# Preparation and node tables in one block of a graph network kernel, with the ranks of edges computed in two places

## Chip, cores and metric
The kernel runs on one core of a Trainium2 chip. The metric is the device time of one execution in microseconds; lower is better.

## The reference
A graph layer and a layer of experts are added to 1250 nodes of width 512:

```python
h = layernorm(x)
kv_in = concat([h[src], edge_attr], -1)              # 20000 edges, 512 + 128 wide
k, v, q = mlp_k(kv_in), mlp_v(kv_in), mlp_q(h)       # mlp: W1, layernorm, relu, W2
logits = sum(q[dst] * k, -1) / sqrt(32)              # 16 heads of 32
alpha = softmax of logits over the edges of one dst
out = segment_sum(alpha * v, dst)
x = x + mlp_no(concat([out, h])) + h
x = x + top1_expert_ffn(layernorm(x)) * its_probability   # 8 experts, 512 -> 256 -> 512
```

`src` and `dst` are integer inputs of 20000 elements. The kernel gives each edge a place ordered by `dst`: its rank.

## The kernel before
The kernel is five blocks, one after the other, with a barrier of all engines between two: `prepare_weights`, `node_tables`, `edges`, `node_output`, `experts`. Weights and activations are split in a high part and a low part (float32r), and a product of the first layer or of the edges' second layer is three matmul passes (high x high, low x high, high x low) that add up in PSUM.

`prepare_weights` loads x as one transfer and the first-layer weights of q, k and v, takes the mean over columns from each weight row (`less_mean`: DVE for q, ACT for k and v, L205 and L270), writes high and low parts (L218, L240, L246), computes the layernorm statistics of x, and turns the edge indices from rows to columns. The destination rows go to DRAM (`dst_rows`).

`node_tables` loops over 10 tiles of 125 nodes (n = 0 to 9). In a tile: DVE normalises x to h (L641), PE turns h (L767), ACT copies it twice (`hT_hi`, `hT`), DVE makes `hT_lo`, PE does the first layers of q and k (L784, 12 matmuls each), the second layer of q of the tile before (L792), then the first layer of v, turns h of the next tile and the normalised query of this one. ACT and DVE do the query's layernorm, add biases and store tables of k, v and q for the gathers of `edges`. h's and the query's turn share the PSUM bank `pT`.

`class Ranks` works in the same loop. A node number is split as 32 * high + low. One-hots of both are made for each of the 160 edge tiles (125 edges each; 16 tiles form a group, 10 groups). PE counts edges by (high, low, tile) (L509), ACT copies the counts (L491), DVE scans them over all tiles (L437), PE adds the totals of the smaller high parts. To look up the base of an edge's node, PE turns the one-hot of the high part for four tiles at a time (L523), ACT copies the result (L498, two buffers), PE multiplies it with the base in fp32 (L542), and DVE picks the column by the low one-hot (L451, L454). The rank inside a tile is one DVE operation for each tile (L466), a comparison of the tile's destinations with a row of them that POOL loads 40 times (`drow`, L400), masked by `earlier`, and summed. `finish` (L475 to L485) adds base and rank (`place_i`) and computes where each node's sum is scattered (`sum_i`, only for the first edge of a node in a tile).

The tables of the module say in which tile n a group is handled; these are written by hand:

```python
ONE_HOTS = [(0, 1, 2), (3, 4, 5), (6, 7, 8), (9,), (), (), (), (), (), ()]
COUNTS = [(), (0, 1, 2), (3, 4, 5), (6, 7, 8), (9,), (), (), (), (), ()]
SCAN, BASE = 4, 5
LOOKUPS = [NONE] * 6 + [((0,), (1,), ()), ((2,), (3,), (4,)), ((5,), (6,), ()), ((7,), (8,), (9,))]
```

`edges` handles 40 supertiles of 4 edge tiles, twice: once for the keys, once for the values, in a software pipeline. `step(t, at, ...)` is called for t = 0 to 3 in each iteration, and `at(d)` is the supertile d iterations ahead. Per tile: PE turns the edge features (L1599), multiplies with the edge rows of W1 (L1590 to L1592), DVE adds the gathered table row (L1381), ACT and DVE do the layernorm (`invert_roots`, L1397), PE turns the result (L1607), ACT makes `hid` and its high part (L1255, L1263), DVE makes the low part (L1410, `split_hidden`, two halves a supertile), and PE does the second layer, 12 matmuls a tile (L1620 to L1622). SP loads features `ef` (L1026), source indices (L1066), and in the values' iterations `drow` of the supertile for `compare`; POOL gathers table rows (L1144). `between` lies between keys and values: the maximum for each node, exponentials, and parts of h for the output network on PE. At the start of `edges` SP loads the column vectors and the first `ef`, ACT and DVE split the second-layer weights (L1363, L1572).

## Time and profile before

| | |
|---|---|
| median of 3 runs | 2148.91 us (2143.18 to 2152.24) |
| profiled execution, its own time | 2157.74 us |
| its span | 2156.0 us |
| PE busy | 1890.1 us, 88% |
| PE weight load | 1455.7 us, 68% |
| DVE busy | 1427.7 us, 66% |
| ACT busy | 1158.7 us, 54% |
| POOL busy | 1209.5 us, 56% |
| mean granted TensorE clock | 0.934 |
| DMA | 306.09 MB, 142 GB/s |

The shares are averages over stages with different limits, so each stage is read by itself, through a window. "PEclk" is the granted TensorE clock as a share of full speed. "Idle before" in a group is the time in which the engine did nothing ahead of these instructions, with what ended it. The two executions differ by chance within about 0.3%, and the profiled one is 8.8 us above the median.

### The profile page before, as it was taken

Reading aid. Unit: us, or ns where it says so; the run is one execution under the profiler, and the core shown is the slowest. Engines: PE = TensorE matmul, PEld = TensorE weight load, DVE = VectorE, ACT = ScalarE, POOL = GpSimd, SP = SyncE. Lnnn points to the kernel's source line nnn. Section 1 sums busy time; section 2 is a strip of 40 time slices with the busy share of each in tenths; the row PEclk is TensorE's granted clock in tenths of the full one; section 3 lists DMA queues with packets and bytes.
Section 4 is the critical chain, followed back from the end, with each engine's and each line's share of the span. In section 5 each row is a group of like instructions: output and inputs, shape, how many; then the busy total and the mean of one; then the engine's idle time right before and its main releaser. Section 6 shows DMA issues by size and latency. Waiting matters only on the chain. (4 is left out here: it accounts for less than half of the span.)

```text
span 2156.0 us, 35503 instructions
## 1 busy us (share of the span) xinstructions
PE 1890.1 (88%) x8866; PEld 1455.7 (68%) x8866; DVE 1427.7 (66%) x3316; ACT 1158.7 (54%) x2207; POOL 1209.5 (56%) x1098
## 2 busy tenths in 40 slices
PE   0678994999999999999799999999999999478592
PEld 0456663788888888888358888788887878335361
DVE  3767554677777777777567777777777777257422
ACT  2342222666666666668246677676666666234220
POOL 0000112677777777777228788788887786433121
PEclk9987785999999999999899999999999999789697
DMA  5422333755555655655447777777777778545133
GB/s 145 152 75 84 90 102 91 227 170 153 176 172 152 173 175 152 173 176 157 152 109 133 146 150 144 131 144 146 147 146 150 140 137 200 108 139 171 49 118 120
DMA packets 207414, 306.09 MB, mean 142 GB/s; under 512 B 60207, under 2 KB 117775, under 8 KB 206963
## 3 DMA queue, kind: packets, MB, share of 16 engines
q0 software_dynamic: 77840, 194.90, 38.8%
q1 hardware_dynamic: 126003, 105.52, 17.3%
q10 hardware_dynamic: 3504, 4.88, 0.7%
q8 instruction: 29, 0.48, 0.1%
q14 instruction: 38, 0.31, 0.0%
HBM read 217.83 MB, written 86.89 MB: 141 GB/s over the span
## 5 line engine op out<-in xcount | busy, mean ns | idle before, releaser
L1620 PE MATMUL edges_pL<-edges_w_hi,edges_hid_hi 128*128 128x512 f32 x1280 | 529.2, 413 | 7.0 <-DVE edges_hid_lo L1410 6.9
L1622 PE MATMUL edges_pL<-edges_w_hi,edges_hid_lo 128*128 128x512 f32 x1280 | 508.2, 397 | 0.0
L1621 PE MATMUL edges_pL<-edges_w_lo,edges_hid_hi 128*128 128x512 f32 x1280 | 507.1, 396 | 0.0
L1178 POOL DMA_INDIRECT sums<-edges_wide,edges_out_at x160 | 271.6, 1697 | 78.7 <-issue 36.5
L1620 PEld LDWEIGHTS edges_pL<-edges_w_hi,edges_hid_hi 128*128 128x128 f32 x1280 | 241.6, 189 | 58.3 <-DVE edges_hid_lo L1410 9.4
L1622 PEld LDWEIGHTS edges_pL<-edges_w_hi,edges_hid_lo 128*128 128x128 f32 x1280 | 241.8, 189 | 58.1
L1621 PEld LDWEIGHTS edges_pL<-edges_w_lo,edges_hid_hi 128*128 128x128 f32 x1280 | 243.0, 190 | 47.9
L1410 DVE TENSOR_TENSOR edges_hid_lo<-edges_hid,edges_hid_hi 128x1024 fp32r<-128x1024 f32 x160 | 196.0, 1225 | 102.8 <-ACT edges_hid_hi L1263 102.1
L1381 DVE TENSOR_TENSOR edges_first<-edges_pF,edges_table 128x512 f32<-128x512 f32 x320 | 218.5, 683 | 30.8 <-PE edges_pF L1592 12.3
L1233 ACT ACTIVATE edges_square<-edges_first 128x512 bf16<-128x512 f32 x320 | 199.3, 623 | 52.1 <-DVE edges_first L1381 51.0
L1144 POOL DMA_INDIRECT edges_table<-first_layer_k,edges_src_at x160 | 187.4, 1171 | 69.6 <-issue 54.2
L1158 POOL DMA_INDIRECT edges_expo<-expo,edges_side_at x160 | 161.6, 1010 | 102.3 <-DMA expo<-late_room 53.8
L1144 POOL DMA_INDIRECT edges_table<-first_layer_v,edges_src_at x160 | 174.1, 1088 | 48.7 <-issue 46.0
L1255 ACT ACTIVATE edges_hid<-edges_pH,edges_be_col_k,edges_g_col_k 128x512 f32<-128x512 f32 x160 | 124.5, 779 | 139.6 <-PE edges_pH L1607 139.2
L1607 PE MATMUL edges_pH<-keep_ident,edges_first 128*128 128x128 f32 x1280 | 194.6, 275 | 2.6 <-DVE edges_first L1403 2.2
L1185 POOL DMA_INDIRECT logits<-edges_out,edges_out_at x160 | 159.1, 995 | 57.4 <-issue 41.2
L1607 PEld LDWEIGHTS edges_pH<-keep_ident,edges_first 128*128 128x128 f32 x1280 | 155.6, 141 | 41.6 <-DVE edges_first L1403 5.6
L1263 ACT ACTIVATE edges_hid_hi<-edges_hid 128x1024 fp32r<-128x1024 f32 x160 | 167.4, 1046 | 0.1
L400 POOL DMA_DIRECT2D node_drow<-dst_rows x40 | 21.7, 544 | 241.6 <-DVE node_same L466 241.6
L1271 ACT ACTIVATE edges_wide_r<-edges_weighted 128x512 fp32r<-128x512 f32 x160 | 100.9, 631 | 97.8 <-DVE edges_weighted L1460 93.7
L1286 ACT ACTIVATE edges_wide<-edges_pS 128x544 f32<-128x544 f32 x160 | 99.3, 621 | 67.7 <-PE edges_pS L1636 64.6
L1468 DVE TENSOR_TENSOR edges_wide_r<-edges_weighted,edges_wide_r 128x512 fp32r<-128x512 f32 x160 | 109.7, 685 | 20.5 <-ACT edges_wide_r L1271 18.9
(393 smaller groups left out, 3603.6 us busy)
## 6 DMA issues: line engine op xcount, KB each, us to landing
edges_ef<-in_edge_attr SPq DMA_DIRECT2D x80, 250.0 KB
tokens<-edges_weighted SPq DMA_DIRECT2D x40, 260.0 KB
node_drow<-dst_rows POOLq DMA_DIRECT2D x40, 256.0 KB, 3.6
edges_drow<-dst_rows SPq DMA_DIRECT2D x40, 256.0 KB, 6.8
sums<-node_zero SPq DMA_DIRECT2D x2, 2992.0 KB
outp_sums<-sums SPq DMA_DIRECT2D x20, 265.6 KB
expert_out<-ffn_y SPq DMA_DIRECT2D x17, 256.0 KB
late_room<-in_L_ffn_W SPq DMA_DIRECT2D x8, 512.0 KB, 12.0
```

The lines of the kernel that those rows point to most:

```text
L1144: pool.indirect_dma_start(out=table[s][:, t, :], out_offset=None, in_=dram.table["kv".index(net)], in_offset=bass.IndirectOffsetOnAxis(ap= ...
L1158: pool.indirect_dma_start(out=expo[s][:, t, :] if net == "v" else query[s][:, t, 0:Q_W], out_offset=None, in_=dram.expo if net == "v" else ...
L1178: pool.indirect_dma_start(out=dram.sums[t % SUM_TABLES], out_offset=where, in_=sum_out[:, t, :], in_offset=None, compute_op=ALU.add).then_ ...
L1185: pool.indirect_dma_start(out=dram.logits, out_offset=where, in_=out[s][:, t, :], in_offset=None).then_inc(out_done[t], 16)
L1233: act.activation(square[:, :], first[s][:, t, :], ACT.Square, scale=D ** -0.5, accum_out=sumsq[s][:, t:t + 1])\
L1263: act.activation(hid_hi[s][:, chunks, :], hid[:, chunks, :], ACT.Copy).then_inc(hid_hi_ready, 1)
L1381: dve.tensor_tensor(first[s][:, t, :], bank[:, :], table[s][:, t, :], ALU.add).then_inc(first_ready, 1)
L1410: dve.tensor_tensor(hid_lo[s][:, chunks, :], hid[:, chunks, :], hid_hi[s][:, chunks, :], ALU.subtract)\
L1607: mm = pe.transpose(pH[c % 2][:, t * P:(t + 1) * P], first[s][:, t, c * P:(c + 1) * P], keep.ident[:, :])
L1620: pe.matmul(pL[t % 2][:, :], hi, w2_hi[:, c, :], start=(c == 0), stop=False)
L1621: pe.matmul(pL[t % 2][:, :], hi, w2_lo[:, c, :], start=False, stop=False)
L1622: mm = pe.matmul(pL[t % 2][:, :], lo, w2_hi[:, c, :], start=False, stop=(c == KC - 1))
```

## The change
`prepare_weights` and `node_tables` become one block, `prepare`. In it:

- x comes as 10 transfers, two tiles ahead of q's weights; the edge rows of W1 of k and v come apart.
- All means and centred high parts are made by ACT (`centre`); DVE makes low parts.
- The one-hots are made ahead of the node tiles. The high part comes from multiplying, adding and subtracting a rounding constant; both are compared as bfloat16. All counts are taken ahead of the tiles, and copied with contiguous writes ("h l t" order) and strided reads.
- The scan is in tile 0, the totals in tile 1. The base is rounded to bfloat16 by ACT (`base_rounded`, tile 1), its rest is made by DVE (`base_rest`, tile 2), and a look-up is two bfloat16 matmuls. The turned one-hots are bfloat16, and go through one PSUM bank. Look-ups are spread over tiles 3 to 9.
- `hT_hi` and `hT_lo` have two buffers, h and the query are turned into banks of their own, and v's first layer lies between the two turns.
- The first two `ef` transfers of `edges` are issued by SP at the end of this block. The column vectors of `edges` go to ACT's queue, the constants of POOL behind the gathers of supertile 1.
- The ranks inside a tile go to the keys' iterations of `edges` (`rank`, four a supertile), with `places` between `invert_roots` and the second half of `split_hidden`; SP loads `drow` there too, and the keys' `out_at` waits for `places`. `place_sums` computes `sum_i` in `between`. PE does two parts of h, in place of four, ahead of turning the ends.

```diff
-    ONE_HOTS = [(0, 1, 2), (3, 4, 5), (6, 7, 8), (9,), (), (), (), (), (), ()]
-    COUNTS = [(), (0, 1, 2), (3, 4, 5), (6, 7, 8), (9,), (), (), (), (), ()]
...
-    LOOKUPS = [NONE] * 6 + [((0,), (1,), ()), ((2,), (3,), (4,)), ((5,), (6,), ()), ((7,), (8,), (9,))]
-    IN_TILE = [NONE] * 6 + [((0,), (1,), ()), ((2,), (3,), (4,)), ((5,), (6,), ()), ((7,), (8,), (9,))]
...
+        self.base_hi = self.counts
+        self.room = [m.sb("room", [P, LOW * EDGE_TILES + 1]), m.sb("room_b", [P, LOW * EDGE_TILES], BF16)]
+        self.base = self.room[0][0:HIGH, :]
+        self.base_lo = self.room[1][0:HIGH, :].rearrange("h (l t) -> h l t", l=LOW)
...
+        self.turned = [m.sb(f"turned{b}", [HIGH, self.TURN, EDGE_ROWS], BF16) for b in range(2)]
...
+        high, dst = self.high_no[:, :], self.keep.dst_f[:, :]
+        link(dve.tensor_scalar(high, dst, 1.0 / self.LOW, -0.5 * (self.LOW - 1) / self.LOW, ALU.mult, ALU.add))
+        link(dve.tensor_scalar(high, high, self.ROUNDING, None, ALU.add))
+        link(dve.tensor_scalar(high, high, -self.ROUNDING, None, ALU.add))
+        link(dve.tensor_copy(self.high_b[:, :], high))
+        link(dve.scalar_tensor_tensor(out=self.low_b[:, :], in0=high, scalar=-float(self.LOW), in1=dst, op0=ALU.mult, op1=ALU.add))
...
+    def base_rest(self, dve):
+        dve.wait_ge(self.hi_ready, 1)
+        flat = "h l t -> h (l t)"
+        dve.scalar_tensor_tensor(out=self.base_lo[:, :, :].rearrange(flat), in0=self.base[:, 0:self.LOW * EDGE_TILES],
+                                 scalar=self.start[:, 0:1], in1=self.base_hi[:, :, :].rearrange(flat),
+                                 op0=ALU.add, op1=ALU.subtract).then_inc(self.lo_ready, 1)
...
-        act.activation(self.counts[:, :, self.group(g)].rearrange("h l t -> h t l"),
-                       self.pB[g % 2][0:self.HIGH, :].rearrange("h (t l) -> h t l", l=self.LOW), ACT.Copy).then_inc(self.counts_ready, 1)
+        act.activation(self.counts[:, :, self.group(g)],
+                       self.pC[g % 2][0:self.HIGH, :].rearrange("h (t l) -> h l t", l=self.LOW), ACT.Copy).then_inc(self.counts_ready, 1)
...
+    def base_rounded(self, act):
+        act.wait_ge(self.base_ready, 1)
+        act.wait_ge(self.start_ready, 1)
+        act.activation(self.base_hi[:, :, :].rearrange("h l t -> h (l t)"), self.base[:, 0:self.LOW * EDGE_TILES], ACT.Identity,
+                       bias=self.start[:, 0:1]).then_inc(self.hi_ready, 1)
...
+            pe.wait_ge(self.turn_ready, k + 1)
             if k + 1 < self.GROUPS * self.TURNS:
                 self.turn(pe, k + 1)
-            pe.wait_ge(self.turn_ready, k + 1)
             for t in range(self.TURN):
-                at = (k - first) * self.TURN + t
-                pe.matmul(self.pL[0:EDGE_ROWS, at * self.LOW:(at + 1) * self.LOW], self.turned[k % 2][:, t, :],
-                          base[:, :, k * self.TURN + t], start=True, stop=True).then_inc(self.looked, 1)
+                at = ((k - first) * self.TURN + t) * self.LOW
+                to = self.pL[0:EDGE_ROWS, at:at + self.LOW]
+                pe.matmul(to, self.turned[k % 2][:, t, :], self.base_hi[:, :, k * self.TURN + t], start=True, stop=False)
+                mm = pe.matmul(to, self.turned[k % 2][:, t, :], self.base_lo[:, :, k * self.TURN + t], start=False, stop=True)
+            mm.then_inc(self.looked, 1)
...
+        LOOKUPS = [(), (), (), (0,), (1,), (2,), (3, 4), (5,), (6, 7), (8, 9)]
+        ZERO_AT = (5, 7)
...
+            for n in range(2):
+                load_x(n)
+            load_w1("q")
+            for n in range(2, EARLY):
+                load_x(n)
+            sp.wait_ge(rows_ready, 2)
+            for half in range(2):
+                sp.dma_start(dram.dst_rows[half * HALF:(half + 1) * HALF, :], rows[:, half, 1, :]).then_inc(rows_stored, 16)
+            load_w1("k")
+            for n in range(EARLY, T):
+                load_x(n)
+            load_w1("v")
...
+            sp.wait_ge(keep.ef_cleared, 2)
+            for s in range(2):
+                sp.dma_start(keep.ef[s][0:EDGE_ROWS, :, :],
+                             w["edge_attr_128"][s * SUPER * EDGE_ROWS:(s + 1) * SUPER * EDGE_ROWS, :]
+                             .rearrange("(t p) f -> p t f", t=SUPER)).then_inc(keep.ef_in[s], 16)
             store_query(T - 1)
...
+            for g in range(EARLY):
+                ranks.copy_counts(act, g)
+            act.wait_ge(small_in, 7 * 16)
+            centre("q")
+            roots(0)
+            for g in range(EARLY, Ranks.GROUPS):
+                ranks.copy_counts(act, g)
+            copy_hT(0)
+            centre("k")
+            roots(1)
+            centre("v")
+            for n in range(T):
+                squares(n)
+                for g in LOOKUPS[n]:
+                    for k in range(g * Ranks.TURNS + (g > 0), (g + 1) * Ranks.TURNS + (g + 1 < Ranks.GROUPS)):
+                        ranks.copy_turned(act, k)
+                if n + 1 < T:
+                    copy_hT(n + 1)
+                copy_qT(n)
+                if n == 1:
+                    ranks.base_rounded(act)
...
+                if n == 0:
+                    split_rest("v")
+                    split_edge_rest("v")
+                    for net in nets:
+                        dve.wait_ge(split[net], 1)
+                if n:
+                    finish_query(n - 1)
+                if n == 0:
+                    ranks.scan(dve)
+                if n == 1:
+                    ranks.take_start(dve)
+                if n == 2:
+                    ranks.base_rest(dve)
+                for g in LOOKUPS[n]:
+                    if g == 0:
+                        dve.wait_ge(rows_stored, 32)
+                    ranks.pick(dve, g)
+                take_row(n, "v")
+                if n == 0:
+                    link(dve.scalar_tensor_tensor(out=keep.x_shift[:, :], in0=mv[:, :, 0], scalar=-1.0, in1=rstd[:, :],
+                                                  op0=ALU.mult, op1=ALU.mult))
+                    link(dve.tensor_scalar(keep.x_scale[:, :], rstd[:, :], 1.0, None, ALU.add))
...
+            for g in range(Ranks.GROUPS):
+                ranks.count_group(pe, g)
             turn_h(0)
             for n in range(T):
+                first_layer(n, "q")
                 if n:
                     second_layer(n - 1)
+                first_layer(n, "k")
+                if n == 1:
                     ranks.add_totals(pe)
+                for g in LOOKUPS[n]:
                     ranks.look_up(pe, g)
                 if n + 1 < T:
                     turn_h(n + 1)
+                if n == 0:
+                    pe.wait_ge(rows_taken, 1)
+                first_layer(n, "v")
+                turn_query(n)
             second_layer(T - 1)
...
+                if net == "k":
+                    awaits(sp, in_ranked, SUPER * (j - 1))
+                elif isinstance(i, int) and j < 2:
+                    sp.wait_ge(in_ranked, SUPER * (SUPERS - 1 + j))
+                else:
+                    awaits(sp, equal_ready, SUPER * (j - 1))
...
+                if net == "k":
+                    sp.wait_ge(places_ready, SUPER * (2 * i + s + 1))
+                else:
+                    sp.wait_ge(sums_placed, 1)
...
+                    if is_supertile(at(3), 1):
+                        constants()
...
+                dve.scalar_tensor_tensor(out=equal[s][:, t, :], in0=drow[s][:, t, :], scalar=dcol[s][:, t:t + 1], in1=earlier[:, :],
+                                         op0=ALU.is_equal, op1=ALU.mult, accum_out=rank_of[s][:, t:t + 1]).then_inc(in_ranked, 1)
...
+            def places(i, s, net):
+                j = 2 * i + s
+                tiles = bass.ds(j * SUPER, SUPER)
+                dve.wait_ge(in_ranked, SUPER * (j + 1))
+                dve.tensor_copy(keep.in_rank[:, tiles], rank_of[s][:, :]).then_inc(ranks_ready, 1)
+                dve.tensor_tensor(keep.place_i[0:EDGE_ROWS, tiles], keep.found[0:EDGE_ROWS, tiles], rank_of[s][0:EDGE_ROWS, :], ALU.add)\
+                   .then_inc(places_ready, SUPER)
...
+            def place_sums():
...
+                link(dve.tensor_copy(fill, fill_i))
+                link(dve.tensor_scalar(leader, keep.in_rank[:, :], 0.0, None, ALU.is_equal))
+                link(dve.tensor_scalar(other, keep.dst_f[:, :], float(NODES), None, ALU.is_lt))
+                link(dve.tensor_tensor(leader, leader, other, ALU.mult))
+                link(dve.tensor_tensor(other, keep.dst_f[:, :], fill, ALU.subtract))
+                link(dve.tensor_tensor(other, other, leader, ALU.mult))
+                link(dve.tensor_tensor(other, other, fill, ALU.add))
+                link(dve.tensor_copy(keep.sum_i, other))
+                dve.sem_inc(sums_placed, 1)
...
+                    each_of("k", rank, at(1), 0)
                 if t == 2:
                     each_of("v", split_expo, at(0))
                     each_of("v", compare, at(1), 1)
+                    each_of("k", rank, at(1), 1)
                     each_of("v", compare, at(1), 2)
+                    each_of("k", rank, at(1), 2)
                     each(split_hidden, at(1), 0)
                 if t == 3:
                     each_of("v", compare, at(1), 3)
+                    each_of("k", rank, at(1), 3)
                     each(invert_roots, at(2))
+                    each_of("k", places, at(1))
                     each(split_hidden, at(1), 1)
...
-                for n in range(4):
+                for n in range(2):
...
-                part_of_h(4)
+                part_of_h(2)
```

## Rows read from the trace of the kernel before

**Rows 1.** Windows: stretch, length, busy us (count) per engine, PEclk, DMA share, GB/s
```profile
0.00:64.00 64.00, 0.77 (x4) 0.55 (x4) 27.15 (x64) 16.77 (x37) 1.51 (x10) 1.00 0.47 122
164.40:180.30 15.90, 14.74 (x58) 10.18 (x55) 14.58 (x15) 3.49 (x9) 0.00 (x0) 0.89 0.12 41
295.00:336.00 41.00, 36.75 (x185) 27.89 (x183) 24.17 (x118) 8.83 (x20) 4.84 (x9) 0.74 0.30 96
```

**Rows 2.** Waits in 60 to 350: us, times, longest us
```profile
DVE node_same L466 <- DMA node_drow<-dst_rows: 28.2, 10, 4.8
...
PE node_pT L767 <- ACT node_hT L732: 20.1, 9, 4.1
```

**Rows 3.** Timeline (start, us), preparation: one issue, first sum, scaling
```profile
10.39 0.87 ACTq L196 DMA_DIRECT2D early_b2k<-in_L_gnn_hk_b  x1
...
43.28 0.63 ACT L205 ACTIVATE prep_scratch<-prep_w_k 128x512 f32<-128x512 f32 x1
...
47.81 0.21 ACT L207 ACTIVATE prep_less_mean_k<-prep_less_mean_k 128x6 f32<-128x6 f32 x1
```

**Rows 4.** DMA issues in 0 to 64: KB, us to landing
```profile
early_b2k<-in_L_gnn_hk_b ACTq DMA_DIRECT2D x1, 256.0 KB, 12.5
```

**Rows 5.** Groups in 40 to 60: busy us, mean ns | idle before
```profile
L218 ACT ACTIVATE keep_w1e_hi_k<-prep_w_k,prep_less_mean_k 128x512 fp32r<-128x512 f32 x1 | 0.7, 712 | 0.0
```

**Rows 6.** Groups in 0 to 400
```profile
L466 DVE SCALAR_TENSOR_TENSOR node_same<-node_drow,keep_dst_f,node_earlier 128x128 f32<-128x128 f32 x160 | 46.7, 347 | 30.3 <-DMA node_drow<-dst_rows 28.2
...
L491 ACT ACTIVATE node_counts<-node_bank 40x512 bf16<-40x512 f32 x10 | 23.0, 2589 | 10.9 <-PE node_bank L509 10.9
...
L437 DVE TENSOR_TENSOR_SCAN node_base<-node_counts 40x5120 f32<-40x5120 bf16 x1 | 10.8, 10818 | 0.1
```

**Rows 7.** Timeline of node tile 5, full clock
```profile
168.81 1.09 PE L784 MATMUL node_pF_k<-early_w_hi_k,node_hT_hi 128*125 128x512 f32 x4
...
171.62 3.60 PE L792 MATMUL node_pQ<-node_w2q,node_qT 128*125 128x512 f32 x8
```

**Rows 8.** Timeline: counts, look-ups, second layer
```profile
91.59 0.87 PEld L509 LDWEIGHTS node_bank<-node_low,node_high 125*40 125x40 bf16 x32 [0.37 <-issue]
...
269.93 0.40 PE L523 MATMUL node_bank<-node_ident_b,node_high 125*40 125x125 bf16 x4
...
270.36 0.58 ACT L498 ACTIVATE node_turned<-node_bank 40x500 f32<-40x500 f32 x1 [1.28 <-PE node_bank L523]
...
271.25 0.40 PE L523 MATMUL node_bank<-node_ident_b,node_high 125*40 125x125 bf16 x4
...
276.35 5.75 PE L792 MATMUL node_pQ<-node_w2q,node_qT 128*125 128x512 f32 x8
...
327.67 0.61 PE L523 MATMUL node_bank<-node_ident_b,node_high 125*40 125x125 bf16 x4
...
330.02 0.61 PE L523 MATMUL node_bank<-node_ident_b,node_high 125*40 125x125 bf16 x4
```

**Rows 9.** Timeline: end of tiles, start of `edges`
```profile
345.27 0.31 DVE L475 TENSOR_TENSOR node_found<-node_found,early_in_rank 125x160 f32<-125x160 f32 x1
...
351.07 0.99 POOL L1215 MEMSET edges_ef<- 128x512 f32 x2 [22.40 <-POOLq L100]
...
358.56 2.29 DVE L1572 TENSOR_TENSOR edges_w_lo<-edges_hid,edges_w_hi 128x2048 fp32r<-128x2048 f32 x1 [7.15 <-ACT edges_w_hi L1363]
...
367.80 0.69 DVE L1381 TENSOR_TENSOR edges_first<-edges_pF,edges_table 128x512 f32<-128x512 f32 x1 [4.67 <-DMA edges_table<-first_layer_k,edges_src_at]
```

**Rows 10.** Windows: keys' iterations
```profile
500.00:600.00 100.00, 100.00 (x495) 82.05 (x494) 72.59 (x145) 67.61 (x125) 77.06 (x74) 1.00 0.54 162
```

**Rows 11.** Timeline in the keys
```profile
713.65 1.23 DVE L1410 TENSOR_TENSOR edges_hid_lo<-edges_hid,edges_hid_hi 128x1024 fp32r<-128x1024 f32 x1
...
715.46 0.39 PE L1620 MATMUL edges_pL<-edges_w_hi,edges_hid_hi 128*128 128x512 f32 x1
```

**Rows 12.** Timeline between keys and values
```profile
1097.45 0.60 ACT L1308 ACTIVATE edges_wide<-edges_pS 125x512 f32<-125x512 f32 x1 [4.08 <-PE edges_pS L1653]
```

792 lines of the change are left out of this document (367 added, 425 removed).

## The prediction

> **What bounds the kernel now.** I read five views in this order. The windows first, because stages have different limits. In the first 64 us PE is busy for 0.77 us: DVE and ACT prepare weights there, each less than half busy, and DMA has a share of 0.47. From 60 to about 345 us the node tiles run. Two stretches say what limits them: an undisturbed tile (15.90 us, PE busy 14.74, clock 0.89) and the tiles that carry rank look-ups (clock 0.74) [rows 1]. In 500 to 600, in the keys' iterations of `edges`, PE is busy all the time at clock 1.00 and DVE for 72.6% [rows 10]. So time can be won ahead of `edges`; inside it nothing of PE's is removed, and what is added to DVE must fit its gaps.
>
> Next the waits between 60 and 350 us: PE waits 20.1 us for `hT` copies ahead of turning the query, and DVE 28.2 us for the `drow` loads of the ranks inside tiles [rows 2]. Both waits go. Third the groups [rows 5, 6], fourth timelines for single steps [rows 3, 7 to 9, 11, 12], fifth the DMA issues for the late vectors [rows 4].
>
> **The preparation, on a new time line.** Nothing from start to `edges` keeps its place, so I rebuild the line and compare its end. ACT centres everything now, so ACT sets it. It waits for the small vectors: `b2k` was issued at 10.39 [rows 3] and took 12.5 us to land [rows 4], so about 24 us, a DMA limit that stays. W1 of q has come by then: x of two tiles and W1 are 1.5 MB, at 122 GB/s [rows 1] 13 us. A sum costs (47.81 - 43.28)/6 = 0.755 us [rows 3], a centred row 0.71 [rows 5]. Centring q is 5 sums, 5 rows and 2 small scalings: 7.5 us, with the root and its tables 1.5 more, 33. Six count copies follow. They took 2.59 us each [rows 6] with strided bf16 writes and contiguous reads; the order is now exchanged. Bounds: 0.58, the turned copy of 500 columns [rows 8], and 2.59. I take 0.65, nearer the copy with contiguous writes, since the reads here come from PSUM as there and the scattered 2-byte writes are what only the old copy had: 4, at 37. Copy of h 1.3, centring k (6 sums, 6 rows) 8.8, root 0.2, centring v 8.8: 56. The first four copies lie ahead of the small vectors' landing and are free.
>
> The square and norm of query 0 follow (2 us), then DVE splits v (5 operations at the 0.71 of the like row: 3.6), takes k (0.7), runs the scan, 10.8 [rows 6], and splits h of tile 1 (0.7). The scan now lies where nothing covers it, since PE's third pass of q waits for that split. PE then has q of tile 1 done at about 77. If the count copies keep their old price, 6 x 1.94 = 12 us less what DMA's lateness hides, 10, is added.
>
> **A plain tile.** A net takes 171.62 - 168.81 = 2.8 us at full clock, the second layer 3.60 [rows 7]: 3 x 2.8 + 3.6 = 12.0. Two turns (2 x 0.4) and their semaphores give 13.4, against 15.9 for the best tile of before [rows 1]. The wait of [rows 2] is gone because h and the query have PSUM banks of their own and v's layer lies between the turns. Eight steps from q of tile 1 to q of tile 9: 107. The rest of the base (`base_rest`, half a scan's length over 5120 columns) holds the first look-up for about 2 (0 to 5).
>
> **The look-ups.** Before, four tiles' turn and look-up repeated every 271.25 - 269.93 = 1.32 us at full clock, and every 330.02 - 327.67 = 2.35 at half clock [rows 8]. Now each turn of four has 8 bf16 passes in place of 4 fp32 matmuls of two passes each. What a bf16 pass with 125 columns of weights costs isn't in the trace. The nearest row: 32 passes of 40 columns' weights and 32 moving columns took 0.87, 0.027 each [rows 8]; scaled by 125/40 it is 0.085, so 0.68 for eight. Lower bound 0.22, upper what fp32 took (1.32 - 0.40). As there is one bank for the turned one-hots, turn (0.40), copy (0.58) [rows 8] and semaphores alternate, at least 1.06 a turn; I take 1.1 at full and 1.6 at half clock. A group of four turns is 4.3 us.
>
> A short stop at ACT's copy is also where the clock fell before: the query's second layer after a look-up took 5.75 [rows 8] against 3.60 [rows 7]. I charge 2.3 for that aftermath in each tile with look-ups: n = 3, 4, 5, 7 with one group are 4 x (4.3 + 2.3) = 26. With two groups (n = 6, 8, 9) the second waits for DVE's pick and runs at half clock: 4.3 + 1.0 + 6.4 + 3.3 = 15, three times 45. Together 72.
>
> After q of tile 9 come k, v, the turn, ACT's four copies, the second layer at half clock and DVE's three steps: 2.8 + 2.8 + 0.5 + 2 + 6 + 2.3 = 16.5. The line ends at 77 + 107 + 2 + 72 + 16.5 = 275. Before, the last reduce was followed at 345.27 by the operations of `finish` [rows 9]. That is -70, and `finish` and its sequence of small steps (2.9 us up to the block's closing) go from here: -73.
>
> The 160 rank operations of 347 ns and their accumulator reads leave the tiles [rows 6]; their gain is in this sum, since no tile waits for a `drow` load.
>
> The Trainium skill, "TensorE: Matmul & The Clock Gate", section "LDWEIGHTS (loading the stationary operand)", puts a weight load at its columns over 1.2 ns whatever the type. By it 125 columns take 104 ns and eight passes 0.83 us, so that a turn would be 1.23 us instead of 1.1, 5 us more over 40 turns; its 33 ns for 40 columns stand against 27 measured in [rows 8], so the trace lies somewhat below the rule.
>
> **The start of `edges`.** From the block's first instructions at 351.07 it took until 367.80 for DVE's first addition of a table row [rows 9]: the gather waited for `src_at`, behind the column vectors and two `ef` loads on SP. `ef` has landed in the block before now and the vectors go on ACT's queue. What is late next is the split of the second layer's weights, `w2_lo`, 358.56 + 2.29 = 360.85 [rows 9], ahead of the addition in DVE's order. The weights alone would give -7, gathers as late as before 0; I put the addition at 363, nearer the weights, as the gathers then wait for one small load: -5.
>
> **The keys' iterations.** DVE gets, for each of 40 supertiles, four rank operations (4 x 0.347 [rows 6], 1.4), one copy of destinations and the two small operations of `places`, at 0.2 to 0.3 each as the small operations of [rows 9]: 2.0 to 2.2 us. A supertile has 80 matmuls, and 495 ran in 100 us [rows 10]: a period of 16.2 us, of which DVE has 27.4% free, 4.4 us. `places` stands between the inverse root and the second half of `hid_lo`; that half ended at 713.65 + 1.23 = 714.88 and PE took its first use at 715.46 [rows 11]: a slack of 0.58 against the 0.3 to 0.5 of `places`. Covered; were it not, 0.2 us x 40 = 8. I take +2 (0 to 8). SP issues 40 more `drow` loads of 256 KB, queued ahead of `ef`; a load is asked for a whole supertile ahead, and DMA has a share of 0.54 [rows 10], so nothing waits. `load_out_at` of the keys waits for `places`, and behind it on SP stand `drow` and `ef` loads, which are needed one supertile later.
>
> **Between keys and values.** The order of PE's parts of h changes nothing, as ACT only copies the part's result at 1097.45 [rows 12], ahead of the exponentials, whatever comes first on PE. `place_sums` is the operations of `finish` again, 2.9 us, and DVE does it while the logits' load, for which it waits there, is under way; uncovered it is +2.9.
>
> **Sum.** -73 - 5 + 2 = -76, rounded to -75 for the rest. The profiled execution took 2157.74 us (span 2156.0), 8.8 above the median of 2148.91. I take the change in us: an execution of 2083 under the profiler, and 2148.9 - 75 = 2074 as the median.
>
> **Rivals.** First, the clock. If it stays at 0.74 [rows 1] from the first look-up on, each plain tile's 12.0 us of matmuls costs 4 us more in seven tiles: +28, 2102. For it: denser look-ups with stops at ACT's copies. Against: in before it recovered in plain tiles (0.89). Second, layout and type bring nothing: count copies at 2.59 (+10) and look-ups at 1.32 and 2.35 a turn (+14): 2098; one alone 2084 or 2088. Third, the clock holds in all tiles, since PE has fewer stops: neither aftermath nor half-clock groups, -26, 2048. Fourth, the other side: the added DVE work in the keys isn't covered, because DVE's idle time lies while PE's buffers are full and its work then is what PE waits for. At 2.2 us x 40 = 88 the gain of 78 is used up and it ends at 2160; it decides from 1.95 us exposed per supertile. Against it: PE never waits in [rows 10]. Fifth, the merger moves the barrier alone and DMA sets the preparation as before: it ends within 10 us of before.
>
> **Chances.** My forecast 0.50; clock stays low 0.15; layout or type bring nothing 0.17; clock holds 0.12; exposed ranks 0.04; no change 0.02. The range 2048 to 2104 takes in the first four at their own times and leaves out the last two and the tails of the outer cases. About 0.5% (10.7 us) is what a measurement of this kernel can tell from no change; faster 0.94, same 0.02, slower 0.04.
>
> **What the profile after would show.** ACT starts centring at 24 and ends near 56; count copies of 0.6 to 0.7; a scan with PE idle behind it; q of tile 1 done near 77; plain tiles of 13 to 14; turns every 1.1 at full clock; the last reduce near 275; the first addition in `edges` 12 us after its block's start; PE at 100% in the keys and DVE near 84%. The prediction fails if PE idles in the keys behind `hid_lo`, if the look-ups aren't bound by the copy, or if the clock's state after them differs from what I charge.

## The result and the profile after

The changed kernel took 2074.22 us, the median of 4 runs (2073.11 to 2077.3), against 2150.57 us (2143.18 to 2153.83, 4 runs) of the kernel before: a ratio of 0.9652, 95% interval 0.9624 to 0.968. Its profiled execution took 2074.64 us with a span of 2072.9 us, 83.1 us less than the profiled execution before; the medians differ by 76.4, since the profiled execution before lay 7.2 us above its median. Below, milestones are compared between the two profiles.

Windows of the profile after, with the columns of [rows 1]: the preparation, node tile 2 (no look-up), node tile 6 (two groups of look-ups), and 100 us of the keys.

```profile
0.00:64.00 64.00, 24.12 (x207) 18.40 (x208) 43.84 (x96) 34.96 (x78) 2.87 (x15) 0.96 0.52 147
84.98:97.63 12.65, 12.65 (x55) 8.97 (x54) 6.85 (x15) 7.82 (x10) 0.00 (x0) 1.00 0.20 62
159.47:185.62 26.15, 24.71 (x152) 18.63 (x150) 9.48 (x20) 8.12 (x17) 0.00 (x0) 0.80 0.49 157
500.00:600.00 100.00, 100.00 (x494) 82.18 (x493) 81.60 (x214) 68.20 (x124) 77.44 (x75) 1.00 0.59 178
```

PE is busy 24.12 us in the first 64, against 0.77 in [rows 1]. Tile 2, a plain tile with neither look-ups nor the scan's wait, takes 12.65 us with PE busy throughout, and PE's waits for copies of h, 20.1 us in [rows 2], are gone. In the keys PE stays at 100% and DVE has gone from 72.59 [rows 10] to 81.60.

The timeline of the preparation after (start, duration): a count copy, the first sum of `centre`, ACT's last centring, PE's first layer of v of tile 0, the scan, and PE's third pass of q and the second layer in tile 1.

```profile
16.69 0.59 ACT L251 ACTIVATE prep_counts<-prep_pR 40x512 bf16<-40x512 f32 x1 [7.62 <-PE prep_pR L273]
...
22.60 0.63 ACT L506 ACTIVATE prep_scratch<-prep_room 128x512 bf16<-128x512 f32 x1 [1.31 <-DMA prep_g_q<-in_L_gnn_hq_g]
...
53.27 0.71 ACT L518 ACTIVATE prep_b_v<-prep_b_v,prep_less_mean_v 128x512 f32<-128x512 f32 x1
...
59.29 2.04 PE L762 MATMUL prep_pF_v<-prep_w_hi_v,prep_hT_hi 128*125 128x512 f32 x4 [6.00 <-DVE prep_w_lo_v L604]
...
60.59 10.82 DVE L226 TENSOR_TENSOR_SCAN prep_room<-prep_counts 40x5120 f32<-40x5120 bf16 x1
...
72.26 2.07 PE L762 MATMUL prep_pF_q<-prep_w_hi_q,prep_hT_lo 128*125 128x512 f32 x4 [4.86 <-DVE prep_hT_lo L623]
...
74.12 4.34 PE L773 MATMUL prep_pQ<-prep_w2q,prep_qT 128*125 128x512 f32 x8
```

ACT starts centring at 22.60 and ends at 53.98. A count copy takes 0.59 us, where [rows 6] had 2.589. PE waits 6.00 us for the low part of v and 4.86 us for the low part of h, which stands behind the scan on DVE. q of tile 1 is done at 74.1.

The timeline of tile 6 after: the first two turns of a group, the first turn of its second group, two more at half clock, and then v's first pass and the next tile's second layer.

```profile
168.66 0.40 PE L286 MATMUL prep_pR<-prep_ident_b,prep_high 125*40 125x125 bf16 x4
...
169.82 0.38 PE L286 MATMUL prep_pR<-prep_ident_b,prep_high 125*40 125x125 bf16 x4 [0.17 <-ACT prep_turned L264]
...
170.96 0.38 PE L286 MATMUL prep_pR<-prep_ident_b,prep_high 125*40 125x125 bf16 x4 [0.17 <-ACT prep_turned L264]
...
173.96 0.38 PE L286 MATMUL prep_pR<-prep_ident_b,prep_high 125*40 125x125 bf16 x4 [0.89 <-DVEq L246]
...
176.58 0.61 PE L286 MATMUL prep_pR<-prep_ident_b,prep_high 125*40 125x125 bf16 x4
...
178.09 0.61 PE L286 MATMUL prep_pR<-prep_ident_b,prep_high 125*40 125x125 bf16 x4
...
180.36 2.05 PE L762 MATMUL prep_pF_v<-prep_w_hi_v,prep_hT_hi 128*125 128x512 f32 x4
...
188.48 3.60 PE L773 MATMUL prep_pQ<-prep_w2q,prep_qT 128*125 128x512 f32 x8
```

At full clock a turn of four edge tiles takes 170.96 - 169.82 = 1.14 us (1.32 in [rows 8]); at half clock 178.09 - 176.58 = 1.51 (2.35 in [rows 8]). Between the groups PE waits 0.89 us for DVE's pick. In this tile the slower clock falls on v's layer (2.05 us for four matmuls instead of 1.1), and the second layer of the query runs in 3.60 instead of 5.75.

The end of the tiles and the start of `edges` after, to be held against [rows 9]:

```profile
263.78 0.69 DVE L661 TENSOR_REDUCE prep_q_row<-prep_first 125x16 f32<-125x512 f32 x1
...
264.49 0.27 SPq L440 DMA_DIRECT2D query<-prep_q_row  x1
...
271.18 15.44 SPq L1060 DMA_DIRECT2D edges_src_at<-keep_src_i  x3
...
277.25 1.10 POOL L1135 DMA_INDIRECT edges_table<-first_layer_k,edges_src_at  x1 [273.42 <-DMA edges_src_at<-keep_src_i]
...
278.96 2.29 DVE L1622 TENSOR_TENSOR edges_w_lo<-edges_hid,edges_w_hi 128x2048 fp32r<-128x2048 f32 x1 [7.45 <-ACT edges_w_hi L1364]
...
283.67 0.69 DVE L1382 TENSOR_TENSOR edges_first<-edges_pF,edges_table 128x512 f32<-128x512 f32 x1 [1.82 <-PE edges_pF L1642]
```

The last reduce ends at 264.47 and the block of `edges` starts at 271.18: 6.7 us pass, in which the last query row is stored. The first addition of a table row comes 12.5 us after the block's start (16.7 before).

| milestone in the profile, us | before | after | difference |
|---|---|---|---|
| q of node tile 1 done | 82.5 | 74.1 | -8.4 |
| last reduce done | 345.4 | 264.5 | -80.9 |
| block of `edges` starts | 351.1 | 271.2 | -79.9 |
| first addition of a table row | 367.8 | 283.7 | -84.1 |
| ACT takes the first part, between keys and values | 1064.1 | 981.7 | -82.4 |
| end of the span | 2156.0 | 2072.9 | -83.1 |

All of the gain lies ahead of the keys: 8.4 us are there when q of tile 1 is done, and 72.5 come from there to the last reduce. From the first addition on the two kernels differ by 1.0 us.

### The profile page after: what moved, and what is told of

It is laid out like the page before. It is cut to its first block and busy times, and to the rows that moved or that the text cites. A ratio compares the mean times of both kernels' runs of the same rounds, so it can differ in the third digit from the quotient of the medians.

```text
span 2072.9 us, 35941 instructions
## 1 busy us (share of the span) xinstructions
PE 1855.1 (89%) x8866; PEld 1431.9 (69%) x8866; DVE 1413.4 (68%) x3401; ACT 1160.6 (56%) x2232; POOL 1187.8 (57%) x1058
## 5 line engine op out<-in xcount | busy, mean ns | idle before, releaser
L1135 POOL DMA_INDIRECT edges_table<-first_layer_k,edges_src_at x160 | 158.9, 993 | 333.6 <-DMA edges_src_at<-keep_src_i 274.2
L1382 DVE TENSOR_TENSOR edges_first<-edges_pF,edges_table 128x512 f32<-128x512 f32 x320 | 218.8, 684 | 42.9 <-PE edges_pF L1642 21.1
L1176 POOL DMA_INDIRECT logits<-edges_out,edges_out_at x160 | 192.3, 1202 | 56.2 <-issue 48.1
L1135 POOL DMA_INDIRECT edges_table<-first_layer_v,edges_src_at x160 | 169.9, 1062 | 48.8 <-issue 45.4
L1253 ACT ACTIVATE edges_hid<-edges_pH,edges_be_col_v,edges_g_col_v 128x512 f32<-128x512 f32 x160 | 119.6, 774 | 4.7 <-PE edges_pH L1657 4.2
```

Of the source, the lines that this page charges most:

```text
L1135: pool.indirect_dma_start(out=table[s][:, t, :], out_offset=None, in_=dram.table["kv".index(net)], in_offset=bass.IndirectOffsetOnAxis(ap= ...
L1176: pool.indirect_dma_start(out=dram.logits, out_offset=where, in_=out[s][:, t, :], in_offset=None).then_inc(out_done[t], 16)
L1253: act.activation(hid[:, c, :], pH[c % 2][:, :], ACT.Relu, bias=be_col[net][:, c:c + 1], scale=g_col[net][:, c:c + 1]).then_inc(hid_ready, 1)
L1382: dve.tensor_tensor(first[s][:, t, :], bank[:, :], table[s][:, t, :], ALU.add).then_inc(first_ready, 1)
```

## The experiments

Each is the changed kernel with one edit, except where it says otherwise. Its time stands against the 2074.22 of the changed kernel; the kernel before took 2148.4 to 2150.1 as the median beside them. The 4 runs of a kernel spread by 2 to 14 us. Three edits below that show little or nothing in the profile (more work on DVE, late `ef`, the order between keys and values) have medians from 2068.35 to 2075.9, and five kernels with the same node tiles have their last reduce between 262.6 and 268.2. So a difference below some 8 us is shown neither by one median nor by the last reduce alone; there the step that was edited is read in the profile.

**Ranks inside tiles back in the node tiles.** The buffers for `drow` lie in the tiles of x that are used up.

```diff
                 for g in LOOKUPS[n]:
+                    ranks.in_tile(dve, g)
                     ranks.pick(dve, g)
...
-                    each(load_drow, at(2))
+                    each_of("v", load_drow, at(2))
...
-                    each_of("k", rank, at(1), 0)
...
-                    each_of("k", places, at(1))
```

> The changed kernel with the ranks inside tiles put back into the node tiles (40 loads of drow by POOL, 160 comparisons on DVE beside the picks of look-ups 0 to 9); the keys have no rank operations and no drow loads. DVE is busy for 88 of 220 us from 80 to 300 in the changed kernel, so if the main theory holds (PE and ACT set the tiles, the move is worth little beyond the drow waits) the 60 us of comparisons are mostly covered: +10 to +20 in the tiles, -1 in the keys, about 2087. Rival: the move is what brought most of the gain, because DVE falls behind where look-ups are: +35 or more, 2110 or later.

2091.38 us (2085.99 to 2094.25), ratio to before 0.9727 (0.9686 to 0.9768): +17.2. The last reduce ends at 285.8, 21.3 later than after the change. One wait and one line of its trace show what is late, DVE's comparisons for the loads:

```profile
DVE prep_x L228 <- DMA prep_x<-dst_rows: 36.5, 10, 6.8
...
180.61 0.35 DVE L228 SCALAR_TENSOR_TENSOR prep_x<-prep_x,keep_dst_f,prep_earlier 128x128 f32<-128x128 f32 x1 [6.69 <-DMA prep_x<-dst_rows]
```

SP's transfer of zeros to `sums` at the end of tile 5, and the window of tile 6 in which the first of these waits lies:

```profile
162.99 0.64 SPq L491 DMA_DIRECT2D sums<-prep_zero  x1
```

```profile
166.00:178.00 12.00, 7.36 (x62) 5.34 (x60) 6.84 (x30) 2.32 (x4) 1.61 (x3) 0.89 1.03 326
```

The pick of a group stands behind its comparisons on DVE, and these behind loads of 256 KB: 36.5 us of waits. Tiles with two groups take 34.4 and 34.2 us instead of 26.2 and 25.6; tiles with one stay within 3 us. So the first theory holds in size (10 to 20), but the cost sits in the two-group tiles, and there the loads share DMA with the zeros for `sums` (2992 KB each, issued at 163.0 and 216.3), with a DMA share of 1.03 in the window above. In the kernel before these were issued at 78.7 and 97.7, ahead of all look-ups. The 17 us are the price of ranks in the tiles together with zeros at this place; what the ranks alone would cost no run shows. In the keys nothing is won back: first addition to the first part is 696.7 us with the ranks gone, 698.0 with them, 696.3 in the kernel before.

**The base in one fp32 part.** `base_rounded` goes too, and `base_rest` becomes one addition in place.

```diff
-                pe.matmul(to, self.turned[k % 2][:, t, :], self.base_hi[:, :, k * self.TURN + t], start=True, stop=False)
-                mm = pe.matmul(to, self.turned[k % 2][:, t, :], self.base_lo[:, :, k * self.TURN + t], start=False, stop=True)
+                mm = pe.matmul(to, self.turned[k % 2][:, t, :], base[:, :, k * self.TURN + t], start=True, stop=True)
```

> The changed kernel with the base in one fp32 part: one fp32 matmul per edge tile instead of two bf16 ones, no base_rounded, base_rest replaced by one addition in place. Main theory: with one bank, a turn of four takes the longer of the copy's chain (1.14 us) and of PE's own 0.40 + 0.94 = 1.34, plus the copy that can no longer hide, 1.34 to 1.9; +0.2 to 0.8 over 40 turns is +8 to +30, less about 3 for the missing rounding: about 2087. Rival: type is worth nothing, since turn, copy and semaphores alternate anyway: 2074 or lower.

2094.59 us (2088.91 to 2102.49), ratio 0.9757 (0.9715 to 0.9799): +20.4; the last reduce is 19.7 later. PE's look-ups of that kernel, one line for four edge tiles:

```profile
108.85 1.06 PE L302 MATMUL prep_pL<-prep_room,prep_turned 40*125 40x32 f32 x8
...
110.17 1.14 PE L302 MATMUL prep_pL<-prep_room,prep_turned 40*125 40x32 f32 x8
...
111.78 1.89 PE L302 MATMUL prep_pL<-prep_room,prep_turned 40*125 40x32 f32 x8
...
114.13 1.88 PE L302 MATMUL prep_pL<-prep_room,prep_turned 40*125 40x32 f32 x8
```

The periods are 1.32 at full clock and 2.35 at half, the very numbers of [rows 8], with one bank instead of two. In fp32 PE's passes set the turn; in bfloat16 at full clock it is the alternation with ACT's copy. The 20 us are more than the 14 that the rival in the prediction had for the type, because the clock falls sooner: here behind the second turn of tile 3. Tiles 4, 5 and 7 take 21.1 us each instead of 18.7, 17.1 and 20.2, and tiles 6 and 8 take 30.2 and 30.1 instead of 26.2 and 25.6.

**The count copies in the old layout.**

```diff
-        act.activation(self.counts[:, :, self.group(g)],
-                       self.pC[g % 2][0:self.HIGH, :].rearrange("h (t l) -> h l t", l=self.LOW), ACT.Copy)
+        act.activation(self.counts[:, :, self.group(g)].rearrange("h l t -> h t l"),
+                       self.pC[g % 2][0:self.HIGH, :].rearrange("h (t l) -> h t l", l=self.LOW), ACT.Copy)
```

> The changed kernel with the count copies in the old layout (contiguous reads, strided bf16 writes). Theory: the copies take 2.4 to 2.6 us again instead of 0.59; the first four lie in ACT's idle time before the small vectors, six lie on ACT's chain: 6 x 1.9 = +11, 2085. Rival: the chain has room elsewhere (DVE or the weights' loads set the end of the preparation): +0 to 4.

2084.96 us (2079.51 to 2089.45), ratio 0.9691 (0.965 to 0.9732): +10.7. Its groups:

```profile
L251 ACT ACTIVATE prep_counts<-prep_pQ 40x512 bf16<-40x512 f32 x5 | 13.6, 2718 | 0.0
L251 ACT ACTIVATE prep_counts<-prep_pR 40x512 bf16<-40x512 f32 x5 | 12.9, 2584 | 8.0 <-PE prep_pR L273 8.0
```

q of tile 0 starts at 48.5 instead of 36.4 and q of tile 1 at 76.8 instead of 65.2: ACT's chain carries all of it, six copies of 2.6 instead of 0.59.

**One more operation on DVE ahead of each rank in the keys.** Its result is read by nothing.

```diff
+                dve.tensor_reduce(again[s][:, t:t + 1], drow[s][:, pair, :].rearrange("p t e -> p (t e)"), AX.X, ALU.add)
                 dve.scalar_tensor_tensor(out=equal[s][:, t, :], ...
```

> The changed kernel with one more DVE operation ahead of each rank operation in the keys: a sum over 256 elements of drow, into a place that nothing reads; 4 more per supertile, about 0.35 us each, 1.4 us more per supertile, 56 us in all. Theory: the keys have room on DVE (about 84% busy now, about 92% with it), PE stays at 100%: +0 to +5. Rival: the ranks have used up the room, and what is added is exposed: +25 to +56.

2068.35 us (2066.87 to 2070.11), ratio 0.9625 (0.9588 to 0.9662), an interval that overlaps that of the change. The window in the keys, and the group of the added operation in 500 to 900:

```profile
500.00:600.00 100.00, 100.00 (x496) 82.17 (x495) 89.34 (x235) 67.39 (x124) 77.43 (x75) 1.00 0.61 182
```

```profile
L1436 DVE TENSOR_REDUCE edges_again<-edges_drow 128x1 f32<-128x256 f32 x99 | 40.9, 413 | 0.9
```

DVE rises to 89.34% and PE stays at 100%. First addition to first part is 696.6 us. The share of DVE grew by 7.7%, and 160 operations of 413 ns are 66 us of added work, which cost nothing; nor do the ranks and their places, which added 9.0% over [rows 10], cost anything that shows. That the median lies 5.9 lower isn't explained by the edit; it is within what medians of such kernels differ by.

**Two banks for the turned one-hots,** the second being the query's second-layer bank.

```diff
-        self.pT = banks[0]
+        self.pT = banks
...
-            pe.wait_ge(self.turn_ready, k + 1)
             if k + 1 < self.GROUPS * self.TURNS:
                 self.turn(pe, k + 1)
+            pe.wait_ge(self.turn_ready, k + 1)
...
+                if LOOKUPS[n]:
+                    pe.wait_ge(q_taken, n)
```

> The changed kernel with two PSUM banks for the turned one-hots (the second is the query's second-layer bank, free at that time), so that PE turns the next four while ACT copies. Theory: one bank makes turn, copy and semaphores alternate at 1.14 us a turn; with two the period is PE's own, 0.4 + 0.5 = 0.9 to 0.95: 40 x 0.2 = -8, and where PE is no longer stopped twice a turn the clock holds in v's layer behind it (3 us in each of seven tiles): -10 to -25 in all, 2050 to 2064. Rival: PE's bf16 passes or ACT's copy already set the period: within 3 us of 2074.

2066.83 us (2063.61 to 2067.89), ratio 0.9623 (0.9607 to 0.964): -7.4. Three turns and v's first pass in tile 3:

```profile
114.22 0.40 PE L286 MATMUL prep_pR<-prep_ident_b,prep_high 125*40 125x125 bf16 x4
...
115.14 0.40 PE L286 MATMUL prep_pQ<-prep_ident_b,prep_high 125*40 125x125 bf16 x4
...
116.05 0.40 PE L286 MATMUL prep_pR<-prep_ident_b,prep_high 125*40 125x125 bf16 x4
...
117.37 1.17 PE L762 MATMUL prep_pF_v<-prep_w_hi_v,prep_hT_hi 128*125 128x512 f32 x4
```

The period is 0.92 us, PE's own work, against 1.14. The last reduce is 7.5 us earlier. Some 30 of the 40 turns run at full clock and gain 0.22 us each, 6.6; at half clock a turn takes 1.51 us with two banks as with one, as PE's own work is then the longer. The clock held behind the look-ups of tiles 3 (1.17 us) and 4, yet not in tiles 5 and 7 or in the two-group tiles (25.1 and 25.0 us against 26.2 and 25.6), so the larger gain that I allowed for didn't come.

**DVE's split of h ahead of scan and `base_rest`.**

```diff
-                if n == 0:
-                    ranks.scan(dve)
...
                 if n + 1 < T:
                     split_h(n + 1)
+                if n == 0:
+                    ranks.scan(dve)
+                if n == 2:
+                    ranks.base_rest(dve)
                 take_row(n, "v")
```

> The changed kernel with DVE's split of h ahead of the scan in tile 0 and ahead of base_rest in tile 2. Theory: PE waited 4.9 us in tile 1 and 2.8 us in tile 2 for that split; both go, and with them the slower clock behind them: -6 to -10 at the last reduce, 2064 to 2068. Rival: DVE is then late with taking q and normalising the next h, and the stall moves there: 0 to -3.

2063.29 us (2059.66 to 2065.57), ratio 0.9609 (0.959 to 0.9628): -10.9. Its timeline in tiles 0 and 1:

```profile
60.48 0.67 DVE L623 TENSOR_TENSOR prep_hT_lo<-prep_hT,prep_hT_hi 128x500 fp32r<-128x500 f32 x1
...
61.20 10.82 DVE L226 TENSOR_TENSOR_SCAN prep_room<-prep_counts 40x5120 f32<-40x5120 bf16 x1
...
66.88 1.09 PE L762 MATMUL prep_pF_q<-prep_w_hi_q,prep_hT_lo 128*125 128x512 f32 x4
...
67.81 3.60 PE L773 MATMUL prep_pQ<-prep_w2q,prep_qT 128*125 128x512 f32 x8
```

The third pass of q follows without a wait, the second layer runs at full clock, and tile 1 takes 12.9 us instead of 19.7. Tile 3, whose h had stood behind `base_rest`, takes 19.8 instead of 26.1. The scan is as long as before and is covered by q, the second layer and k.

**The start of `edges`:** `src_at` of two supertiles made in the block before, the split of the second-layer weights moved behind the first supertile's squares and roots.

```diff
+            for s in range(2):
+                sp.dma_start(keep.src_at[s][:, :], keep.src_i[:, s * SUPER:(s + 1) * SUPER]).then_inc(keep.src_at_in[s], 16)
             store_query(T - 1)
...
                     each(invert_roots, at(2))
+                    if is_supertile(at(2), 0):
+                        dve.wait_ge(w2_hi_ready, 1)
+                        dve.tensor_tensor(w2_lo[:, :, :], hid[:, :, :], w2_hi[:, :, :], ALU.subtract).then_inc(weights_split, 1)
```

> The changed kernel with the first two src_at copies made in the preparation block as ef is, and with the split of the keys' second-layer weights behind the first supertile's squares on ACT and its roots on DVE. Theory: the first addition of a table row came 12.4 us after the block's start because src_at took 6 us to land and DVE did w2_lo first; now the gather starts at once: first addition 4.5 to 6 us after the start, -6 to -8, 2067. Rival: what is late next is the chain through the first supertile's own steps or the weights (5.7 us to land, 4.2 to split): -2 or less.

2068.01 us (2064.95 to 2069.2), ratio 0.9626 (0.9607 to 0.9645): -6.2. In its profile the block starts at 275.2:

```profile
276.04 1.10 POOL L1140 DMA_INDIRECT edges_table<-first_layer_k,keep_src_at  x1 [272.20 <-issue]
...
279.88 0.79 PE L1647 MATMUL edges_pF<-keep_w1e_hi_k,edges_efT_hi 128*128 128x512 f32 x1 [3.57 <-DVE edges_efT_lo L1380]
...
282.13 0.69 DVE L1388 TENSOR_TENSOR edges_first<-edges_pF,edges_table 128x512 f32<-128x512 f32 x1 [2.31 <-DMA edges_table<-first_layer_k,keep_src_at]
```

The first gather is issued at 276.04, and the first addition follows 6.9 us after the block's start instead of 12.5. From the last reduce to the first addition it takes 14.0 us instead of 19.2; that is the gain. From the addition on to the first part it takes 694.6 us, so nothing is given back in the keys.

**v's first layer ahead of the look-ups and of h's turn,** from tile 1 on; tile 0 keeps its order.

```diff
+                first_layer(n, "v")
                 for g in LOOKUPS[n]:
                     ranks.look_up(pe, g)
                 if n + 1 < T:
                     turn_h(n + 1)
-                first_layer(n, "v")
                 turn_query(n)
```

> The changed kernel with the first layer of v ahead of the look-ups and of the turn of h (as before the change), so that the two turns follow each other and q of the next tile comes next. Theory: v's 2.8 us no longer cover the copies of h: PE waits about 2 us a tile for hT_hi and hT_lo, +18 over nine tiles, less up to 3 us per look-up tile if v runs at full clock: +5 to +15, 2079 to 2089. Rival: the banks of their own did the whole work and the position is worth nothing: within 3 us of 2074.

2080.36 us (2075.61 to 2083.3), ratio 0.9689 (0.9671 to 0.9708): +6.1, and 4.1 at the last reduce. The median lies in the expected range, but the reason isn't there: PE waits for `hT_hi` three times, 0.8 us in all, and not 2 us a tile, and tile 2 takes 13.2 us instead of 12.65. So the waits of [rows 2] went by the banks of their own, and the position of v's layer is worth about half a microsecond in a plain tile. The other differences between the tiles go both ways and are about as large between kernels with the same tiles, so what the 6.1 consists of stays open.

**`ef` loaded at the start of `edges` again.**

```diff
+            for s in range(2):
+                load_ef(0, s, "k")
             rolled(sp, step, between)
```

> The changed kernel with the first two ef loads issued at the start of edges again, ahead of src_at. Theory: they put src_at and the first gather 2 to 3 us later and land at about 9 us after the start; the first addition comes 15 to 16 us after the block's start instead of 12.4: +3, 2077. Rival: the weights' split sets that start in either kernel: 0.

2075.9 us (2071.03 to 2079.24), ratio 0.9651 (0.9632 to 0.9671). The median shows no difference. In its profile the last query row is stored, and the block of `edges` starts, at:

```profile
267.28 0.25 SPq L440 DMA_DIRECT2D query<-prep_q_row  x1
...
272.74 1.00 SPq L1008 DMA_DIRECT2D keep_ef<-in_edge_attr  x2
```

The first addition comes 15.1 us after the block's start, against 12.5. But the block starts 5.5 us after the last reduce, against 6.7 in the changed kernel, where the two `ef` transfers are issued ahead of that store. From the last reduce to the first addition it is 20.6 us here and 19.2 there: between these two profiles the early `ef` is worth 1.4 us, not 2.6, and too little for the medians.

**PE's order between keys and values as before the change.**

```diff
-                for n in range(2):
+                for n in range(4):
                     part_of_h(n)
```

> The changed kernel with PE's order between keys and values as before: four parts of h ahead of turning the ends, one behind, instead of two and one. Theory: worth nothing, since ACT's copies of the parts and the exponentials follow the same chain: within 2 us of 2074. Rival: PE's turn of the ends is late behind two more parts of 5 matmuls, about 2 x 2.2 us: +2 to +4.

2071.25 us (2070.5 to 2072.37), ratio 0.9636 (0.962 to 0.9652). From the first part to the last it takes 42.7 us, against 43.4 in the profile of the change and 42.7 in that of before: the order is worth nothing that can be seen, as in another profile with the changed order (that of the start of `edges`) it takes 42.7 as well.

**The three edits together:** two banks, split of h first, start of `edges`.

> The changed kernel with three edits together: two banks for the turned one-hots, DVE's split of h ahead of scan and base_rest, and the early src_at with the later split of the second-layer weights. Each alone gave 2066.8, 2063.3 and 2068.0 against 2074.2. If they are independent the sum is -7.4 - 10.9 - 6.2 = -24.5, 2050. Rival: two of them take away the same slow-clock stretches behind look-ups, and the sum is -15, 2059.

2048.31 us (2047.4 to 2052.86), ratio to before 0.9529 (0.9513 to 0.9545): -25.9 against the change. The three alone sum to 24.5. They add up, as they work in different places: turns, tiles 0 and 2, start of `edges`. This is the fastest version, 101 us below the kernel before.

**Four edits:** the same, and v's high part by DVE ahead of taking query 0.

```diff
                 if n == 0:
+                    round_values()
+                    split_rest("v")
+                take_query(n)
```

> As the three edits together, and v's centred high part made by DVE with its low part ahead of taking query 0, instead of by ACT at the end of its chain. Theory: ACT's chain (5 sums, rewriting 6 rows for v up to 53.9 us) and then norm and low part held PE's first layer of v of tile 0 from 53 to 59.3; it starts near 54.6 now: -4 to -5 against the three edits, 2046. Rival: the query's norm is then late, PE waits for its turn instead: 0 to -1.

2049.56 us (2048.6 to 2055.85), ratio 0.9535 (0.9519 to 0.9551): no gain over the three. Its timeline:

```profile
56.02 1.63 PE L775 MATMUL prep_pF_v<-prep_w_hi_v,prep_hT_hi 128*125 128x512 f32 x4 [1.99 <-DVE prep_w_lo_v L614]
...
61.18 10.82 DVE L226 TENSOR_TENSOR_SCAN prep_room<-prep_counts 40x5120 f32<-40x5120 bf16 x1
...
72.23 0.23 PE L279 MATMUL prep_pL<-prep_total,prep_before 40*40 40x1 f32 x2 [2.24 <-DVE prep_total L228]
...
73.70 1.09 PE L749 MATMUL prep_pH<-keep_ident,prep_h 125*128 125x125 f32 x4 [1.23 <-DVE prep_h L625]
```

v of tile 0 starts at 56.02 instead of 59.4, but DVE begins the scan at 61.18, as it did without the edit (61.24). PE then waits 2.24 us for the scan's total and 1.23 for the next h. The 3.3 us came back as waits for DVE: the four operations that it took over (1.7 us) fill time in which it had waited for ACT, and all the rest of its work still stands ahead of the scan. The rival, a PE wait later on, came true at another place than I named.

**What the runs leave open.** Taking back one part at a time cost 20.4 us (type), 17.2 (ranks, with the zeros' place), 10.7 (layout of the counts), 6.1 (v's position, open) and 1.7 (`ef`), 56 of the 76 us, and such costs need not add up. No run takes back the banks of their own, the spread of the look-ups, or the merger of the two blocks alone.

## Why the prediction was right, and where it was not

**The preparation.** Start and end of ACT's chain (24 and 56 forecast, 22.6 and 54.0 measured), the count copy (0.65, measured 0.59), the scan that nothing covers (PE waits 4.86) and q of tile 1 (77, measured 74.1) came out close. The terms written down for q of tile 1 make 73.8 and PE's pass 1.9 more, so 77 held over a microsecond that no term accounts for. The old layout costs 10.7 where I had 10.

**Plain tile.** 13.4 was forecast, 12.65 measured: the turns and their semaphores cost 0.65 us over the 12.0 of matmuls. With v's layer ahead of both turns the tile took 13.2.

**Look-ups.** 1.1 and 1.6 us a turn were forecast and 1.14 and 1.51 measured. The reason holds as well at full clock: PE and ACT alternate, since a second bank brings the turn to 0.92. At half clock it doesn't hold: there a turn is 1.51 with one bank or two. The bfloat16 pass is cheaper than my 0.085: with two banks a turn of 0.92 leaves 0.52 for eight passes beside the 0.40 of turning, 0.065 each. The aftermath of 2.3 us was mis-sized. It fell on v's layer instead of the query's second layer, and not in every tile: tiles 4, 5 and 7 took 18.7, 17.1 and 20.2 where 20.0 was forecast, and tile 5 ran at clock 1.00 throughout. Another kernel with the same node tiles (late `ef`) has 20.1 for tile 5, so what decides this isn't known. Tiles 6 and 8 took 26.2 and 25.6 where 28.4 was forecast. Tile 3 took 26.1 where 22 was: PE waited 2.8 us for the split behind `base_rest`, and v's layer ran at half clock.

The Trainium skill, "TensorE: Matmul & The Clock Gate", section "LDWEIGHTS (loading the stationary operand)", puts a weight load at its columns over 1.2 ns, which is 104 ns for 125 columns. The traces don't agree for bfloat16: at full clock eight passes, each with its load, take 0.92 - 0.40 = 0.52 us, 65 ns a pass, while fp32 look-ups of two passes took 1.32 - 0.40 = 0.92 us for eight, 115 ns a pass.

**The sum ahead of `edges`.** The last reduce was put at 275 and came at 264.5. Of the 10.5 us, 2.9 are the preparation, 5 the tiles from 1 to 9 (160 us from q done to q done, against 165), and the rest the last tile. One step failed: I took a further 2.9 us off for `finish`, and took the early `ef` for free. In the kernel before, SP issued the store of the last query row while `finish` ran:

```profile
345.38 0.25 SPq L612 DMA_DIRECT2D query<-node_q_row  x1
```

The next block started 5.7 us after the last reduce. Without `finish`, and with `ef` late, it is 5.5: as far as the profiles show, the store and the block's closing set this time, and `finish` had been hidden behind them, so taking it away gave 0.2 us and not 2.9. With the two `ef` transfers ahead of the store it is 6.7, 1.2 more (6.3 to 7.4 in the other kernels that have them there). At the block's start -73 was forecast and -79.9 measured, so the surplus in the terms before outweighs this error.

**Start of `edges`.** -5 forecast, -4.2 measured, of which 1.2 had been lost at the end of the block before. I named the weights as what is late next; `src_at` is nearly as late: the gather starts 6.1 us after the block, and with the gather issued at once the addition still followed it by 6.1 us. Taking both away gave 5.6 us more.

**Keys and the part between.** +2 forecast, +1.7 measured to the first part, but that isn't the ranks: two other kernels with them take 696.5 and 696.6 us for this stretch, the one without them 696.7 and the kernel before 696.3. The ranks cost nothing that shows. DVE came to 81.6% where 84 was forecast, in part because the small operations took under 0.2 us. `places` lies in front of the half of `hid_lo` as feared, but takes little:

```profile
711.58 0.17 DVE L1441 COPY keep_in_rank<-edges_rank_of 128x4 f32 x1
...
711.68 0.18 DVE L1442 TENSOR_TENSOR keep_found<-keep_found,edges_rank_of 125x4 f32 x1
...
711.86 1.23 DVE L1411 TENSOR_TENSOR edges_hid_lo<-edges_hid,edges_hid_hi 128x1024 fp32r<-128x1024 f32 x1
```

**The rivals.** That layout and type bring nothing is refuted, 10.7 and 20.4. That added DVE work in the keys is exposed is refuted by 66 us more of it. The clock fell at groups of look-ups and recovered: 0.80 over tile 6, but the query's second layer in tile 7 ran in 3.60 us, at full clock. Neither the rival that it stays low nor the one that it holds came true.

**By median** the forecast of 2074 lies on the measured 2074.22. That is closer than the steps were: my change of -75 is 8 us less than the 83.1 between the two profiles. The medians moved by 76.4 only, as the profiled execution of before lay 7.2 above its median and that of after 0.4; which part of the 83.1 is chance of that one execution, two profiles can't say. The terms missed by 2.9, 5, 2.6 and 4 us in both directions, so that the median is met to 0.2 us is luck; that it lies near isn't.

## What to carry to other kernels

Look for what stands in an engine's queue between two short steps that another engine waits for: the scan of 10.8 us cost 4.9 us of waiting and a slower clock only because it stood ahead of a split of 0.7 us, as `base_rest` did two tiles on, and moving the two splits gave 10.9. When two engines hand a single buffer back and forth, the period is the sum of both steps unless one engine's own work is longer, so ask for a second buffer before making either step cheaper. Work moved into a loop that another engine bounds is free only while the engine that gets it has room; add a dummy operation to measure the room that is left. And before a step at the end of a block is counted as gain, look for the transfer that ends later.

## What the runs showed of the hardware

A copy from PSUM with strided reads and contiguous bfloat16 writes took ACT 0.59 us for 512 columns; with the stride on the side of the bfloat16 writes 2.58 to 2.72 us, over four times as long. At full clock a bfloat16 pass with 125 columns of weights and 32 moving columns took 0.065 us of PE's time, an fp32 one 0.115. The scan over 5120 columns took 10.82 us, 2.1 ns a column. `base_rest`, a scalar_tensor_tensor over as many, took half of that, in the profile of the changed kernel:

```profile
96.40 5.53 DVE L237 SCALAR_TENSOR_TENSOR prep_room_b<-prep_room,prep_start,prep_counts 40x5120 bf16<-40x5120 f32 x1
```
